# Group loops written out, reciprocals moved later, one normalisation cut in four

## The edit

The loops of TensorE, ScalarE and VectorE over windows and units become Python loops, so that every turn is code of its own and every semaphore wait has a constant. The reciprocals of a batch's eight 128-column parts, done before beside maxima 11 and 15 of one window, 3, 7, 11, 15 of the next and 3, 7 of the third, are done beside 15, then 2, 5, 8, 11, 14, then 2, 5. POOL's inverse roots and second normalisation, before in one run after the first expert block of a unit's second window, become pieces after four successive expert blocks, beginning with the unit's first window.

```diff
                     for w in range(2 * RING + 1):
                         window(w)
                     assert is_ffn(TAIL(0) - 1) and is_ffn(TAIL(B - 2) - 1)
-                    with pe.Fori(0, B - 2) as b:
+                    for b in range(B - 2):
                         for i in range(2 * RING):
                             pair(TAIL(b) + i, (1 + i) % (2 * RING), steps=FFN_STEPS, after=FFN_STEPS, i=(TAIL(0) + i - FFN_FIRST) % 4,
                                  tail_of=b if i == 1 else None)
...
                     act.wait_ge(fill_stored, 16)
                     for w in range(TAIL(0)):
                         window(w)
-                    with act.Fori(0, B - 2) as b:
+                    for b in range(B - 2):
                         for i in range(2 * RING):
                             exponentials(TAIL(b) + i, steps=FFN_STEPS, i=(TAIL(0) + i - FFN_FIRST) % 4,
                                          project_of=b if i == 1 else None)
...
 
 
 
-                    FIRST_DIVISORS, NEXT_DIVISORS, LAST_DIVISORS = {11: 0, 15: 1}, {3: 2, 7: 3, 11: 4, 15: 5}, {3: 6, 7: 7}
+                    FIRST_DIVISORS, NEXT_DIVISORS, LAST_DIVISORS = {15: 0}, {2: 1, 5: 2, 8: 3, 11: 4, 14: 5}, {2: 6, 5: 7}
                     ROW_STATISTICS = {7: 0, 9: 1, 11: 2, 12: 3}
 
                     def half_units(n, sums_of=None, last_sums_of=None, rows_of=None):
...
                     for i in range(ITEMS):
                         reduce_item(i, 2, 0)
                     negate(2, 0)
-                    with dve.Fori(1, first_of(0) - 1) as n:
+                    for n in range(1, first_of(0) - 1):
                         half_units(n)
-                    with dve.Fori(0, B - 2) as b:
-                        ch.turn(b, 2 * NT)
+                    for b in range(B - 2):
                         half_units(first_of(b) - 1, sums_of=b)
                         half_units(first_of(b), last_sums_of=b)
                         half_units(first_of(b) + 1, rows_of=b)
                         half_units(first_of(b) + 2)
-                        ch.end_turns(B - 2)
                     half_units(first_of(B - 2) - 1, sums_of=B - 2)
                     half_units(first_of(B - 2), last_sums_of=B - 2)
                     half_units(first_of(B - 2) + 1, rows_of=B - 2)
...
                             ch.link(ts(half, half, -0.5, 1.5, ALU.mult, ALU.add))
                             ch.link(tt(r8[:], r8[:], half, ALU.mult))
 
-                    def normalise(b):
-
-                        ch.link(tt(y, y, over_channels(mean_var2[:, :, 0]), ALU.subtract))
-                        ch.link(tt(y, y, over_channels(r8[:]), ALU.mult))
-                        ch.link(tt(y, y, over_rows(gam_row), ALU.mult))
-                        pool.wait_ge(beta_added, b + 1)
-                        xt = batch_of(X, b)
-                        tt(xt, y, xt, ALU.add).then_inc(result_ready, 1)
+                    def normalise(b, piece):
+
+                        if piece == 0:
+                            ch.link(tt(y, y, over_channels(mean_var2[:, :, 0]), ALU.subtract))
+                        elif piece == 1:
+                            ch.link(tt(y, y, over_channels(r8[:]), ALU.mult))
+                        elif piece == 2:
+                            ch.link(tt(y, y, over_rows(gam_row), ALU.mult))
+                        else:
+                            pool.wait_ge(beta_added, b + 1)
+                            xt = batch_of(X, b)
+                            tt(xt, y, xt, ALU.add).then_inc(result_ready, 1)
 
                     def unit(u, start_of=None, end_of=None):
 
...
                         split_max(2 * u + 1)
                         first_rows(2 * u)
                         ffn(2 * u, 0)
+                        if end_of is not None:
+                            inverse_roots(end_of)
+                            normalise(end_of, 0)
                         ffn(2 * u, 1)
+                        if end_of is not None:
+                            normalise(end_of, 1)
                         if start_of is not None:
                             divide(start_of)
                         ffn(2 * u, 2)
...
                         first_rows(2 * u + 1)
                         ffn(2 * u + 1, 0)
                         if end_of is not None:
-                            inverse_roots(end_of)
-                            normalise(end_of)
+                            normalise(end_of, 2)
                         for t in range(2, STEPS):
                             stage_v(u + 1, t)
                             if t == 4:
                                 ffn(2 * u + 1, 1)
+                                if end_of is not None:
+                                    normalise(end_of, 3)
                         ffn(2 * u + 1, 2)
                         if u % NG == NG - 1:
                             add_bias(u // NG)
```

More of the change, by code:

```diff
@@ L67, in __init__ @@
     def __init__(self, eng, sem):
-        self.eng, self.sem, self.n, self.base, self.outer = eng, sem, 0, 0, []
+        self.eng, self.sem, self.n = eng, sem, 0
     def done(self, ins):
@@ L74, in settle @@
     def settle(self):
-        self.eng.wait_ge(self.sem, self.base + self.n)
+        self.eng.wait_ge(self.sem, self.n)
     def link(self, ins):
@@ L79, in link @@
         self.settle()
[L81 to L89, removed]
 def row(vec, n=P):
@@ L288, in first_tile @@
         def first_tile(w):
[L289 to L292, removed]
+            return (w * (STEPS * U) + len(TURN_STEPS) * (w >= FFN_FIRST)
+                    + FFN_TILES * min(max(w - FFN_FIRST, 0), FFN_WINDOWS))
         def logits_tile(t, u, steps):
@@ L781, in last_product @@
                                 product(w, t - 1, steps)
-                            elif not (isinstance(w, int) and w == 0):
+                            elif w:
                                 product(w - 1, STEPS - 1, after)
@@ L1019, in take_sums @@
                         act.wait_ge(sums_stored, w * (U * 16) + CREDIT_SUMS - U * 16)
-                        nc.scalar.copy(sums[:, bass.ds(w & 1, 1), :].rearrange("p o q -> p (o q)"),
+                        nc.scalar.copy(sums[:, w % 2, :],
                                        bank[:, 6, :]).then_inc(sums_out, 1)
@@ L1047, in take_results @@
                         act.wait_ge(tile_ready, first_tile(w) + (n + 1))
-                        if not isinstance(w, int) or w >= FFN_FIRST + 2:
+                        if w >= FFN_FIRST + 2:
                             act.wait_ge(y_placed, block_of(w - 2, k) * 16 + 16)
@@ L1060, in exponentials @@
                                                      ACT.Exp).then_inc(tile_out, 1)
-                                if t == 0 and u == U - 1 and not (isinstance(w, int) and w == 0):
+                                if t == 0 and u == U - 1 and w:
                                     take_sums(w - 1)
```

## What the kernel has to compute

```python
xn = layernorm(x)                      # x: 4 batches x 1024 tokens x 128
x + attention(xn) + experts(xn)

# attention: 16 heads of 8 channels
logits = einsum('bhqd,bhkd->bhqk', Q, K) / scale * scale_matrix
attn = softmax(logits, axis=-1)
out = einsum('bhqk,bhkd->bhqd', attn, V)
x1 = xn + positions + out @ Wo.T + bo
normalized = (x1 - mean) / sqrt(var + eps)      # the second normalisation
attention = normalized * gamma + beta

# experts: 8 of 128 -> 512 -> 128, the two best per token, relu between
out = sum over the token's two experts of relu(xn @ w1 + b1) @ w2 + b2
```

## Baseline

| | |
|---|---|
| time, median of 3 (lowest to highest) | 984.7 us (981.15 to 988.2) |
| time of the profiled execution | 984.52 us |
| its span | 982.7 us |
| TensorE matmul (PE) busy | 849.1 us, 86% |
| VectorE (DVE) busy | 744.4 us, 76% |
| ScalarE (ACT) busy | 689.5 us, 70% |
| GpSimd (POOL) busy | 442.3 us, 45% |
| mean granted TensorE clock | 0.917 |
| VectorE's idle time before the 24 reciprocals of 128x128, for the sums | 9.2 us |

### One profiled run, no edit

The page is one execution under the profiler, slowest core; times in us unless marked ns, Lnnn a source line. Parts: engine busy times, 40 slices in busy tenths (PEclk is TensorE's granted clock), DMA queues, the critical chain, the costliest instruction groups (busy, mean ns, idle before and its releaser), DMA issues.

```text
span 982.7 us, 18319 instructions
## 1 busy us (share of the span) xinstructions
PE 849.1 (86%) x5621; PEld 326.1 (33%) x5621; DVE 744.4 (76%) x849; ACT 689.5 (70%) x1491; POOL 442.3 (45%) x634
## 2 busy tenths in 40 slices
PE   1764979999999899999889899999899899999671
PEld 1551311111233334344334334343333334333111
DVE  7968789999877787777667688787677687877016
ACT  2131248888888788888668688888688688888670
POOL 4444656764344535334615335344635245346310
PEclk9765579999999999999989899999999999999785
DMA  8126534222252624242332524243333523230773
GB/s 282 63 68 197 102 88 133 87 76 63 67 151 68 176 90 130 70 137 84 98 99 81 172 69 129 68 133 90 88 108 99 159 73 113 68 115 10 97 118 107
DMA packets 69761, 103.87 MB, mean 106 GB/s; under 512 B 12655, under 2 KB 47599, under 8 KB 69535
## 3 DMA queue, kind: packets, MB, share of 16 engines
q0 software_dynamic: 22944, 55.77, 20.6%
q1 hardware_dynamic: 43914, 45.03, 15.9%
q10 hardware_dynamic: 2804, 1.85, 0.8%
HBM read 75.30 MB, written 31.02 MB: 108 GB/s over the span
## 4 chain that ended last, share of the span: by engine, by line
issue 36%; POOL 24%; PE 15%; DMA 10%; DVE 9%; SPq 2%; ACT 2%; POOLq 1%; ACTq 0%; DVEq 0%
POOL shared L1533 6%; PE bank L671 6%; DMA shared<-weight_rows,weight_row 5%; PE bank L717 5%; POOL y_rows L1545 4%; POOL shared L1542 3%; DMA y_rows<-shared 2%; POOL VS L1503 2%; PE bank L706 2%; SPq L493 1%; DVE row_max L1318 1%; ACT shared L1059 1%; POOL max_parts L1514 1%; DMA attn_sums<-sums 1%; POOL XP L1568 1%
## 5 line engine op out<-in xcount | busy, mean ns | idle before, releaser
L1318 DVE TENSOR_REDUCE row_max<-bank 128x1 f32<-128x1024 f32 x512 | 614.2, 1220 | 157.1 <-PE bank L671 147.8
L1059 ACT ACTIVATE shared<-bank 128x512 f32<-128x512 f32 x1024 | 541.9, 611 | 108.0 <-PE bank L706 97.0
L671 PE MATMUL bank<-KS,QS 48*128 48x512 bf16 x1024 | 309.5, 398 | 37.2 <-DVE row_max L1318 24.0
L706 PE MATMUL bank<-QS,KS 51*128 51x512 bf16 x1024 | 324.5, 393 | 16.4 <-DMA QS<-max_parts 7.4
L717 PE MATMUL bank<-shared,VS 128*32 128x512 f32 x2048 | 280.5, 620 | 0.7 <-ACT shared L1059 0.7
L671 PEld LDWEIGHTS bank<-KS,QS 48*128 48x128 bf16 x1024 | 62.0, 95 | 311.9 <-DVE row_max L1318 149.0
L1503 POOL COPY VS<-V 128x32 f32<-128x32 f32 x128 | 25.1, 211 | 242.2 <-PE bank L717 242.1
L706 PEld LDWEIGHTS bank<-QS,KS 51*128 51x128 bf16 x1024 | 71.8, 94 | 92.4 <-ACT shared L1059 68.5
L1040 ACT ACTIVATE shared<-bank,shared 128x128 f32<-128x128 f32 x288 | 82.3, 368 | 22.0 <-PE bank L742 22.0
L742 PE MATMUL bank<-shared 128*128 128x128 f32 x576 | 86.5, 295 | 5.7 <-DMA shared<-weight_rows,weight_row 5.7
L1533 POOL DMA_INDIRECT shared<-weight_rows,weight_row x72 | 69.6, 967 | 44.2 <-DMA shared<-weight_rows,weight_row 29.2
(11 more groups left out here) (206 smaller groups left out, 526.8 us busy)
## 6 DMA issues: line engine op xcount, KB each, us to landing
slot_rows<-shared SPq DMA_DIRECT2D x1, 4644.0 KB, 14.5
shared<-slot_rows SPq DMA_DIRECT2D x24, 193.5 KB
attn_sums<-sums SPq DMA_DIRECT2D x128, 32.0 KB
X<-y_rows POOLq DMA_DIRECT2D x2, 2048.0 KB, 19.9
q_parts_rows<-parts SPq DMA_DIRECT2D x24, 128.0 KB, 2.4
QS<-max_parts SPq DMA_DIRECT2D x192, 2.0 KB
work<-attn_sums SPq DMA_DIRECT2D x6, 512.0 KB, 5.9
KS<-k_parts_rows SPq DMA_DIRECT2D x31, 96.0 KB
```

Of the source, the lines that this page charges most:

```text
L671: last = mm(bank[:, 2 * (i % 2) + c, :], QS[rows, q:q + P], KS[rows, k:k + CH], start=True, stop=True)
L706: mm(logits_bank(t, u, wide, steps), KS[rows, k:k + P], QS[rows, q:q + CH], start=True, stop=True).then_inc(tile_ready, 1)
L1059: nc.scalar.activation(probs[:, t % 2, u, :], logits_bank(t, u, wide, steps), ACT.Exp).then_inc(tile_out, 1)
L1318: v_.tensor_reduce(row_max[:, half, n:n + 1], two_banks(2 * (i % 2)), AX_X, ALU.max).then_inc(item_read, 1)
```

## A guess before measuring

TensorE was taken to set the pace from about 350 to 890 us, its stalls not hidden; savings of about 9, 7 and 4 us made 20, taken as 18 for waits returning elsewhere, giving 967 us, range 958 to 981.

## Measured

Change in run time: -3.6%.

The changed kernel took 949.9 us (median of 4 executions, 948.95 to 950.41) against 986.2 us for the kernel before (median of 4): ratio 0.9638, 95% interval 0.9598 to 0.9678. That is 36.3 us less, twice what was forecast and outside the range.

A forecast was written before the change was run, and what follows sets the result against it.

The forecast's parts named there:

- The three kinds of stall: TensorE's stalls at long loops' turns, at weights late behind POOL's normalisation, and at reciprocals waiting for sums; together 20 us.
- the four terms: Loops about 9 us, normalisation pieces 7 us, reciprocals about 4 us, less what comes back as waits elsewhere: 18 us taken.
- The loops, 9 us forecast: Where VectorE's and ScalarE's long loops go back, idling 3.90 and 5.73 us; plain code should give back about 9 us.
- The pieces, 7 us forecast: POOL's normalisation delays weights; with the clock TensorE loses 4 to 5 us, twice; pieces of about 2 us save 7 us.
- The reciprocals, 4 us forecast: First reciprocals wait for sums in transit, 9.2 us of VectorE in three batches; TensorE waits 2.81 us in one; about 4 us.
- Two us for waits that come back: Of the 20 us together, some comes back as waits elsewhere, so 18 us was taken.
- The strongest way to the other side: Fetching 16 written-out windows beside heavy transfers stalls every second window, some 45 us: about 1,012 us; slower by over 1%: 0.06.

## Looking back

### Why the prediction was too small

The forecast was 967 us, 18 us less than before: 9 us for the loops, 7 for the pieces of the normalisation, 4 for the later reciprocals, less 2 for waits that come back elsewhere. Measured were 949.9 us, 36.3 us less.

The main cause of the outcome: TensorE sets the pace with 25.0 us per window of 512 queries, and eight windows of the kernel before were longer than that, because TensorE stood still in them or, in five of them, ran for a while at a lower granted clock (0.84 to 0.94 over the window). All eight are now 25.03 to 25.12 us; together they went from 231.65 to 200.50 us, 31.2 of the 34.1 us between the spans of the two traces. The three kinds of stall were named rightly. Done alone, writing out the loops gave 12.0 us (972.4 against 984.4 us), the pieces of the normalisation 11.3 us (973.1 us), the later reciprocals 8.8 us (975.6 us). Each of the four terms failed in size. Two premises were off as well: TensorE was said to set the pace from about 350 us on, but one of the eight windows lies before that; and each stall was said to be followed by a lower clock, but three of the eight kept the full clock.

In the table, the length of the eight windows in us, in the trace of each kernel. Windows that a part should leave alone differ by up to 1.7 us from trace to trace, so that a single cell is no finer than that.

| window of the kernel before, us from the start | before | loops written out | reciprocals moved | pieces | all three |
|---|---|---|---|---|---|
| 318.87 to 345.98: first reciprocals | 27.11 | 27.52 | 25.01 | 28.82 | 25.12 |
| 449.19 to 475.75: normalisation | 26.56 | 26.57 | 26.55 | 25.09 | 25.03 |
| 475.75 to 508.09: late weights, VectorE's turn | 32.34 | 29.11 | 32.22 | 29.12 | 25.03 |
| 508.09 to 535.05: after the turn | 26.96 | 25.01 | 27.44 | 26.26 | 25.03 |
| 535.05 to 568.08: ScalarE's and TensorE's turn, reciprocals | 33.03 | 26.80 | 30.89 | 32.50 | 25.12 |
| 670.99 to 697.55: normalisation | 26.56 | 26.58 | 26.55 | 25.09 | 25.03 |
| 697.55 to 726.79: late weights | 29.24 | 29.17 | 30.10 | 25.09 | 25.03 |
| 751.89 to 781.74: first reciprocals | 29.85 | 28.97 | 25.18 | 30.11 | 25.11 |
| sum | 231.65 | 219.73 | 223.94 | 222.08 | 200.50 |

- **The loops, 9 us forecast, 12.0 measured.** The 9 came from comparing two stretches of eight windows, 221.81 us with the turns of the long loops in it and 212.38 us without. The second was taken as a control, but it held the longest wait for the sums, worth 29.85 - 25.18 = 4.7 us, and the first only one worth 33.03 - 30.89 = 2.1 us. With that put right the difference is 221.81 - 212.38 + 4.7 - 2.1 = 12.0 us, the measured amount (to the tenth by luck, since the corrections come from single windows). The turns themselves are shown: with the loops alone written out, the windows of VectorE's turn fell by 5.2 us and that of ScalarE's and TensorE's turn by 6.2 us.
- **The pieces, 7 us forecast, 11.3 measured.** POOL's normalisation in one run makes the weights of the next expert work late. The step priced TensorE's waits for them, 2.74 and 2.96 us, with the clock behind them at 4 to 5 us each, and took only "most" of it, 7 us. It left out that TensorE had already lost 1.5 us a batch one window earlier, to a negation on VectorE that took 2.30 us instead of 0.17 beside POOL's last operation. That loss was part of the same price: with the negation made short in the kernel before, the time didn't fall (986.5 against 984.3 us), because TensorE then waited 4.00 us for the weights instead of 2.74. The whole delay, two windows together, was 26.56 + 29.24 - 2 x 25.09 = 5.6 us a batch, and twice that is the 11.3 us. Whether it is the cutting or the start one window earlier that brings the weights in time isn't shown.
- **The reciprocals, 4 us forecast, 8.8 measured.** The step counted one wait of TensorE, 2.81 us, and little else. VectorE waited 9.2 us for the sums in three places, and by the program TensorE can run at most two maxima ahead of VectorE. So the waits reached it in all three: in the first as 1.67 us, and 0.52 us more behind ScalarE; in the second as 1.38 and 0.44 us, just before its own loop's turn; in the last as 2.81 and 0.44 us with a lower clock behind them (0.94 over the window). By windows it was 2.1, 2.1 and 4.7 us. That the sums were late, and not the spacing, is shown by starting the reciprocals four maxima later at about the old spacing: 8.6 us.
- **Two us for waits that come back.** None came back. In the changed kernel the longest wait of TensorE between 292 and 880 us is 1.1 us.
- **The strongest way to the other side**, code fetched beside heavy transfers for about 1,012 us, was rightly given little weight. What the instruction queues moved even fell from 0.84 + 0.39 MB to 0.75 + 0.29 MB, and no window written out shows such a wait.

The three parts add to 32.1 us, the whole change gave 36.3 us. Part of the difference is the base: the parts were compared with a median of 984.4 us (24 executions), the whole with 986.2 us (4); against 984.4 us the whole gives 34.5 us. The intervals of the ratios, 0.25 to 0.5% each, cover the rest, and putting the normalisation back in one run, which cost 13.4 us against 11.3 gained by the pieces alone, doesn't settle it. Whether the parts help each other by a few us stays open.

### What to carry to other kernels

Where one engine sets a regular pace, cut the trace at an instruction that comes once per period: the excess of a period over the undisturbed one is the price of a stall, with the clock and all its small waits in it, while a single row of waits showed about half of it here (2.96 of 5.6 us at the second batch's late weights). Before a stretch serves as the control for another, take the other stalls out of it. And before a delay is priced, ask what the same engine waits for next: here a delay in front of a longer wait cost nothing by itself, and taking it away gained nothing.

### What the runs showed of the hardware

- **The way back of a long loop.** VectorE stood 3.90 us at the turn of a loop over four units, though its next logits were ready. ScalarE stood 5.73 us at the turn of a loop over eight windows, of which the last 1.8 us lie behind its input; TensorE, whose loop turns in the same window, stood 2.40 us. With the loops written out all these gaps vanished. VectorE's loop over a single unit left gaps of only 0.24 to 0.32 us. The Trainium skill (Runtime: NRT & Kernel Launch, Instruction fetch mechanics) says that a taken branch whose target lies outside the pages held must fetch it before execution goes on. No run here shows that this fills the gaps: of the kernel's 99 instruction packets four moved between 557 and 565 us and one between 501 and 506 us, but with the loops written out one moved beside the latter place too.
- **A short VectorE operation held by a POOL operation.** The multiplication of 128x16 float32 by -1 took 2.30 us when it began just after a POOL addition of 2.36 us, and ended with it. Of its 32 executions in the kernel before, 25 took 0.2 us or less; the other seven (0.51 to 2.30 us) all began beside a POOL operation on 128x1024 elements and ended with it. Written as a reduction, all 32 took 0.17 us or less, eight of them beside such an operation. The Trainium skill (SBUF — State Buffer, SBUF: two separate sides) describes a port pair that VectorE, in a mode that uses two ports, and GpSimd hold in turn for a whole instruction; both numbers agree with it. Which mode the multiplication ran in, no run shows.
- **The clock after a stall.** In the 12 us from 556 us of the kernel before, with TensorE's stall of 2.40 us at the turn of its own and ScalarE's loop, the granted clock averaged 0.57, between its two levels of 1.2 and 2.4 GHz, and in the next 12 us it was 1.00. Eight matmuls of L742 took 2.07 us there, and 1.16 us at the full clock. Not every stall did that: the window with TensorE's waits of 1.67 and 0.52 us kept 1.00.
